# A projection of q, k and v with its rotation over swapped tiles, a two-deep layer norm, and GpSimd only splitting off the parts

### Which function is being tuned?

```python
h = _layernorm(x, axis=-1) * (1 + ca) + sa
# layer 0: 32 heads of 8, 8 key heads
Q = (x @ Wq.T).reshape(b, s, H, D)
K = (x @ Wk.T).reshape(b, s, KVH, D)
V = (x @ Wv.T).reshape(b, s, KVH, D)
def _apply_rope(x, cos, sin):
    return x * cos + _rotate_half(x) * sin
...
# layer 1: 16 heads of 16, 4 key heads, the same rotation, and then
q = q / jnp.linalg.norm(q, axis=-1, keepdims=True).clip(1e-12) * qk_temp[None]
k = k / jnp.linalg.norm(k, axis=-1, keepdims=True).clip(1e-12)
```

### What was edited?

The rows of q are put in another order: the first tile holds the first half of every head's features and the second tile the second half. So the swap of halves in the rotation is a swap of the two tiles: two multiplications per tile, and then one subtraction and one addition on VectorE. Both tiles are split together, in operations of 1024 columns. The layer norm gets two sets of buffers; mean and centring run two batches ahead, and the squares too. In layer 1 one set of lengths serves both q tiles; the inverse is taken of the squared length, and ScalarE takes the root while it spreads it. The orders of work on all engines are new. The order of the six pairs of parts changes, so that parts that stand several times are stored by one command. The attention of layer 0 reads the new layout. GpSimd only does the subtractions that split off the parts.

Lines that go out stand in the kernel above; of the projection only what comes in is shown.

```diff
-PAIRS6 = [(0, 0), (0, 1), (1, 0), (1, 1), (0, 2), (2, 0)]
+PAIRS6 = [(0, 0), (0, 1), (0, 2), (1, 0), (1, 1), (2, 0)]
+RUNS = [(0, 3), (3, 5), (5, 6)]
...
+        RING = 2
...
+        QSTORES, KSTORES = (1, 1) if unit else (5, 3)
+        shape = [[P, DT, S], [KV, S]]
+        rot = [[sb(pre + f"rot_{x}{u}", shape[t]) for t, x in enumerate("qk")] for u in range(2)]
+        rot_sin = [sb(pre + f"rot_sin_{x}", shape[t]) for t, x in enumerate("qk")]
+        rest = [sb(pre + f"rest_{x}", shape[t]) for t, x in enumerate("qk")]
+        parts = [[sb(pre + f"parts_{x}{u}", [shape[t][0], PARTS] + shape[t][1:], BF16) for t, x in enumerate("qk")]
+                 for u in range(2)]
...
+        ps_x = [ps(pre + "ps_q", [P, DT, S]), ps(pre + "ps_kv", [P, S])]
...
+        norm = Norm(k, pre + "ln", sb, ps, L.n, SA, CA, RING)
...
+                def store_q(b, u):
+                    sp.wait_ge(s_p3, 2 * b + 3)
+                    src, done = parts[u][0], s_out[u][0]
+                    if unit:
+                        sp.dma_start(qs[ds(b, 1), :, :, :, :].rearrange("o p (t d) h n -> (o d h) (p t) n", t=DT),
+                                     src[:, :, :, :].rearrange("r p t n -> r (p t) n")).then_inc(done, 16)
+                        return
+                    to = qs[ds(b, 1), :, :, :].rearrange("o (r t d) h n -> t (o d h) r n", t=DT, d=L.HD // DT)
+                    for part, (lo, hi) in enumerate(RUNS):
+                        if hi - lo == 1:
+                            sp.dma_start(qs[ds(b, 1), lo * L.HD:hi * L.HD, :, :].rearrange("o (t d) h n -> (o d h) t n", t=DT),
+                                         src[:, part, :, :]).then_inc(done, 16)
+                            continue
+                        for t in range(DT):
+                            one = src[:, part, t, :].rearrange("p (o n) -> p o n", o=1).broadcast_to([P, hi - lo, S])
+                            sp.dma_start(to[t, :, lo:hi, :], one).then_inc(done, 16)
+                def store_k(b, u):
+                    sp.wait_ge(s_p3, 2 * b + 4)
+                    src, done = parts[u][1], s_out[u][1]
+                    if unit:
+                        sp.dma_start(ks[ds(b, 1), :, :, :, :].rearrange("o p d g n -> (o d g) p n"),
+                                     src[:, :, :]).then_inc(done, 16)
+                        return
+                    for lo, hi in RUNS:
+                        sp.dma_start(ks[ds(b, 1), lo * L.HD:hi * L.HD, :, :].rearrange("o (r d) g n -> (o d g) r n", d=L.HD),
+                                     src[:, 0:hi - lo, :]).then_inc(done, 16)
+                def one(b, u, _):
+                    store_q(b, u)
                     sp.wait_ge(s_vpad, b + 1)
                     sp.dma_start(vs[ds(L.G * b, L.G), :, :].rearrange("g p n -> p g n"),
                                  vpad[u][:, :, :, :].rearrange("p g q n -> p g (q n)")).then_inc(s_vout[u], 16)
+                    store_k(b, u)
...
+                def product_q(b, u, t):
+                    if t == 0:
+                        pe.wait_ge(norm.s_h, b + 1)
+                        wait(pe, s_xread, 2 * b - 1)
                     for c in range(DT):
+                        mm = pe.matmul(ps_x[0][:, t, :], wq[:, c, t * P:(t + 1) * P], h[:, u, c, :],
+                                       start=(c == 0), stop=(c == DT - 1))
+                    mm.then_inc(s_x if t else s_first, 1)
+                def product_kv(b, u):
+                    wait(pe, s_xread, 2 * b)
+                    wait(pe, s_vT, b)
+                    for c in range(DT):
+                        mm = pe.matmul(ps_x[1][:, :], wkv[:, c, :], h[:, u, c, :], start=(c == 0), stop=(c == DT - 1))
+                    mm.then_inc(s_x, 1)
...
+                def head_sums(b, t):
+                    pe.wait_ge(s_sq, 2 * b + t + 1)
+                    wait(pe, s_unit, 2 * (b - 1) + t + 1)
                     for q in range(QT):
+                        dst, tile = ps_n[t][:, q * HEADS[t]:(q + 1) * HEADS[t]], slice(q * P, (q + 1) * P)
+                        if t == 0:
+                            for c in range(DT):
+                                mm = pe.matmul(dst, sq[0][:, c, tile], head_of[0][:, 0:HEADS[0]],
+                                               start=(c == 0), stop=(c == DT - 1))
+                        else:
+                            mm = pe.matmul(dst, sq[1][:, tile], head_of[1][0:KV, 0:HEADS[1]], start=True, stop=True)
...
+                def one(b, u, _):
+                    if exists(b):
+                        product_q(b, u, 0)
+                    if exists(b + 1):
+                        norm.pe_var(pe, b + 1, 1 - u)
+                    if exists(b):
+                        product_q(b, u, 1)
+                    if unit and exists(b - 1):
+                        over_rows(b - 1, 0)
+                    if exists(b + 1):
+                        norm.pe_spread(pe, b + 1, 1 - u)
+                    if exists(b + 2):
+                        norm.pe_mean(pe, b + 2, u)
+                    if exists(b - 1):
+                        if unit:
+                            head_sums(b - 1, 1)
+                        turn_v(b - 1)
+                    if exists(b):
+                        product_kv(b, u)
+                        if unit:
+                            head_sums(b, 0)
+                    if unit and exists(b - 1):
+                        over_rows(b - 1, 1)
+                norm.pe_mean(pe, 0, 0)
+                norm.pe_mean(pe, 1, 1)
+                norm.pe_var(pe, 0, 0)
+                norm.pe_spread(pe, 0, 0)
...
+                def over_tiles(a):
+                    return a.rearrange("p (o n) -> p o n", o=1).broadcast_to([P, DT, S])
+                def turn_q(b, u, t):
+                    if t == 0:
+                        dve.wait_ge(s_first, b + 1)
+                        wait(dve, s_rest, 2 * b - 3)
+                        wait(dve, s_rot[0], b)
+                    else:
+                        dve.wait_ge(s_x, 2 * b + 1)
+                    dve.tensor_tensor(rot[u][0][:, t, :], ps_x[0][:, t, :], cos[0][:, :], ALU.mult)
+                    last = dve.tensor_tensor(rot_sin[0][:, t, :], ps_x[0][:, t, :], sin[0][:, :], ALU.mult)
+                    if t:
+                        last.then_inc(s_xread, 1)
+                def add_q(b, u):
+                    dve.wait_ge(s_xread, 2 * b + 1)
+                    dve.tensor_tensor(rot[u][0][:, 0, :], rot[u][0][:, 0, :], rot_sin[0][:, 1, :], ALU.subtract)
+                    dve.tensor_tensor(rot[u][0][:, 1, :], rot[u][0][:, 1, :], rot_sin[0][:, 0, :],
+                                       ALU.add).then_inc(s_rot[0], 1)
+                def turn_k(b, u):
+                    n, half = 2 * b + 1, KV // 2
                     dve.wait_ge(s_x, n + 1)
+                    wait(dve, s_rest, n - 3)
+                    wait(dve, s_rot[1], b)
+                    dve.tensor_tensor(rot[u][1][:, :], ps_x[1][0:KV, :], cos[1][0:KV, :], ALU.mult)
+                    dve.tensor_tensor(rot_sin[1][0:half, :], ps_x[1][half:KV, :], sin[1][half:KV, :], ALU.mult)
+                    dve.tensor_tensor(rot_sin[1][half:KV, :], ps_x[1][0:half, :], sin[1][0:half, :],
                                       ALU.mult).then_inc(s_xread, 1)
+                def invert(b, t):
+                    n = 2 * b + t
+                    dve.wait_ge(s_sum, n + 1)
+                    dve.tensor_scalar(bounded[t][:, :], ps_n[t][:, 0:QT * HEADS[t]], 1e-24, None,
+                                      ALU.max).then_inc(s_bounded, 1)
+                    dve.wait_ge(s_bounded, n + 1)
+                    wait(dve, s_wide, n - 1)
+                    dve.reciprocal(inv[t][:, :], bounded[t][:, :]).then_inc(s_inv, 1)
+                def to_unit(b, u, t):
+                    dve.wait_ge(s_over, 2 * b + t + 1)
+                    if t == 0:
+                        last = dve.scalar_tensor_tensor(out=rot[u][0][:, :, :], in0=rot[u][0][:, :, :],
+                                                        scalar=temp[:, 0:1], in1=over_tiles(ps_n[0][:, :]),
                                                         op0=ALU.mult, op1=ALU.mult)
                     else:
+                        last = dve.tensor_tensor(rot[u][1][:, :], rot[u][1][:, :], ps_n[1][0:KV, :], ALU.mult)
                     last.then_inc(s_unit, 1)
+                def one(b, u, _):
+                    if exists(b):
+                        turn_q(b, u, 0)
+                    if exists(b + 1):
+                        norm.dve_invert(dve, b + 1)
+                    if exists(b):
+                        turn_q(b, u, 1)
+                        add_q(b, u)
+                    if unit and exists(b - 1):
+                        to_unit(b - 1, 1 - u, 0)
+                    if exists(b + 1):
+                        norm.dve_scale(dve, b + 1, 1 - u)
+                    if exists(b + 2):
+                        norm.dve_centre(dve, b + 2, u)
```

(198 more changed lines are left out.)

178 lines of the change are left out of this document (40 added, 138 removed).

### Where does the old version spend its time?

How to read it: one execution, slowest core, us unless ns; L and a number is a source line. 1 busy time by engine, 2 the same in 40 slices (tenths; PEclk the granted TensorE clock), 3 DMA queues, 4 the chain that set the end, 5 groups by cost and what they waited for, 6 DMA issues and landing times. The chain is left out here.

```text
span 3011.9 us, 51244 instructions
## 1 busy us (share of the span) xinstructions
PE 2394.3 (79%) x16627; PEld 1602.8 (53%) x16656; DVE 1561.2 (52%) x1977; ACT 1273.8 (42%) x2309; POOL 778.2 (26%) x1029
## 2 busy tenths in 40 slices
PE   6758888888887699998847545479699699999971
PEld 4421222222223377775635434357577599999971
DVE  2548888888884433326737601043243355555544
ACT  1326888888883244333410034312344343443420
POOL 1330000000000222222320000000372266656646
PEclk9778999999999799998868767796699799999985
DMA  3441111111112100001258576623020222222214
GB/s 136 116 144 44 58 59 59 59 59 59 59 59 88 43 1 0 0 20 34 60 95 106 66 107 109 108 95 147 31 77 35 84 74 72 76 76 73 73 54 146
DMA packets 150650, 215.47 MB, mean 72 GB/s; under 512 B 27592, under 2 KB 108520, under 8 KB 145896
## 3 DMA queue, kind: packets, MB, share of 16 engines
q1 hardware_dynamic: 144384, 197.01, 25.6%
q0 software_dynamic: 6144, 16.79, 1.8%
HBM read 123.40 MB, written 89.52 MB: 71 GB/s over the span
## 5 line engine op out<-in xcount | busy, mean ns | idle before, releaser
L1158 DVE TENSOR_REDUCE att_top<-att_ps_m 128x2 f32<-128x1024 f32 x512 | 602.9, 1220 | 110.6 <-PE att_ps_m L997 110.6
L1132 ACT ACTIVATE att_prob<-att_ps_s 128x512 f32<-128x512 f32 x1024 | 528.6, 603 | 106.7 <-PE att_ps_s L1013 106.6
L1013 PE MATMUL att_ps_s<-att_qx,att_kx 51*128 51x512 bf16 x1024 | 293.1, 381 | 79.7 <-ACT att_prob L1132 79.6
L2166 POOL TENSOR_TENSOR exp_hid_low<-exp_hid,exp_hid_high 128x256 fp32r<-128x256 f32 x320 | 242.6, 778 | 208.1 <-DVE exp_hid_high L2203 208.1
L1024 PE MATMUL att_ps_o<-att_prob,att_v 128*32 128x512 f32 x2048 | 273.6, 606 | 0.1
L2203 DVE CAST exp_hid_high<-exp_hid 128x256 fp32r<-128x256 f32 x320 | 189.9, 610 | 96.5 <-ACT exp_hid L2136 95.4
L997 PE MATMUL att_ps_m<-att_kx,att_qx 48*128 48x512 bf16 x1024 | 201.1, 389 | 24.1 <-DMA att_v<-v_rows 17.1
L1013 PEld LDWEIGHTS att_ps_s<-att_qx,att_kx 51*128 51x128 bf16 x1024 | 78.7, 94 | 244.7 <-ACT att_prob L1132 210.8
L125 PE MATMUL exp_ps_h<-exp_x_low,exp_w_high 128*128 128x256 f32 x640 | 183.1, 286 | 0.0
L126 PE MATMUL exp_ps_h<-exp_x_high,exp_w_low 128*128 128x256 f32 x640 | 183.0, 286 | 0.0
L127 PE MATMUL exp_ps_h<-exp_x_high,exp_w_high 128*128 128x256 f32 x640 | 182.9, 286 | 0.0
(11 more groups left out here) (276 smaller groups left out, 5359.3 us busy)
## 6 DMA issues: line engine op xcount, KB each, us to landing
o_rows<-att_o SPq DMA_DIRECT2D x96, 256.0 KB, 2.1
q_parts<-prj_parts SPq DMA_DIRECT2D x144, 128.0 KB, 1.9
exp_w<-in_exp_w SPq DMA_DIRECT2D x16, 1024.0 KB
att_qx<-q_parts SPq DMA_DIRECT2D x128, 96.0 KB
max_qx<-q_parts SPq DMA_DIRECT2D x48, 256.0 KB
att_qx<-q_parts SPq DMA_DIRECT2D x48, 256.0 KB
expert_rows<-row_zero SPq DMA_DIRECT2D x42, 256.0 KB, 3.1
exp_rows<-expert_rows SPq DMA_DIRECT2D x42, 256.0 KB
```

What stands on the lines that cost most here:

```text
L1013: pe.matmul(ps_s[bank(kt, i)][:, :], kx[u][lo:lo + ROWS_S, kt * P:(kt + 1) * P], qx[u][lo:lo + ROWS_S, jj, :], start=True, stop=True).then ...
L1132: act.activation(prob[:, kt % 2, HEADS[h], :], ps_s[bank(kt, h)][:, :], ACT.Exp, scale=SCALE).then_inc(s_prob, 1)
L1158: dve.tensor_reduce(top[w][:, :, m:m + 1], ps_m[m % RING][:, :, :], AX.X, ALU.max).then_inc(s_top, 1)
L2166: pool.tensor_tensor(hid2[v][1][:, f, :], hid[f % KEEP][:, :], hid2[v][0][:, f, :].bitcast(FP32), ALU.subtract).then_inc(s_hid_low, 1)
```

### What were the times without the change?

| | us |
|---|---|
| time, median of 3 runs (lowest, highest) | 3013.96 (3000.91, 3015.52) |
| the profiled execution's own time | 3013.69 |
| its span in the profile | 3011.9 |
| busy in the span: PE, DVE, ACT, POOL | 2394.3, 1561.2, 1273.8, 778.2 |
| first multiplication by a sine to the last store's issue, layer 0 | 57.8 to 214.55 |
| the same, layer 1 | 1368.52 to 1531.40 |

### What did the forecast say?

It took a ring of hand-offs to bound layer 0's projection and TensorE, busy for most of each batch, layer 1's. Sum: 3014 - 44 (layer 0) - 28 (layer 1) + 6 (start-up, drain) = 2948 us, range 2922 to 2982.

### Faster or slower?

Change in run time: -2.7%.

The kernel took 2931.33 us after the change (median of 4 runs, 2922.78 to 2933.79) against 3014.36 us before: a ratio of 0.9729 with a 95% interval of 0.9696 to 0.9763. The profiled execution took 2931.41 us, its span 2929.6 us.

The account below looks back on a forecast made before the run.

Parts of the forecast that it names:

- a ring of hand-offs between the engines: Layer 0 projection: no engine is full; the next product waits on mean through shift, 19.6 us from batch to batch.
- The saving in layer 0: Layer 0 projection: seven periods falling from 19.6 to about 13.3 us save some 44 us.
- The ring's remaining sum: Layer 0 after the change: deviation, rotation, scale, shift, square, splitting into parts and 0.9 us of hand-offs, about 13.3 us.
- 16.5 us per batch: Layer 1 projection: about 15 us of TensorE work at full clock plus some lost clock, down from 20.5 us.
- 28 us saved: Layer 1 projection: seven periods at 16.5 instead of 20.5 us.
- 6 us for start-up and drain: Loss against the gain: second batch's mean and centring ahead of the loop, and a longer drain in layer 1.
- Layer 1's waits for shift, squares and variance: Layer 1 projection: these TensorE waits go, along with one spread over rows of about 1 us.
- VectorE's removed operation: Projection: VectorE loses one of four 0.69 us operations per q tile, on the ring only in part.
- Stores: Ends of the projection phases: fewer store commands carry the same bytes, so each end stays about as it is.
- The way to slower: ScalarE's order puts both GpSimd passes, 4.6 us, into the ring with store waits: 16 batches 1.3 us longer, 3035 us; 0.03.

### Why was the prediction right, and where it was not?

The time lay in the range (2931.33 us for 2948 forecast, 2922 to 2982), and the direction and the place were right: the two projection stages lost 40.5 and 39.5 us, together 80.1 of the 82.3 us by which the span fell. The main cause in layer 0 is the layer norm that runs a batch ahead; in layer 1 it is this lead together with the rest of the new projection, and neither alone. Point by point:

- **Layer 0: a ring of hand-offs between the engines sets the period, and a layer norm that runs a batch ahead breaks it. Right.** This lead (two sets of buffers; mean, centring and squares a batch earlier) is the main cause there. With the lead alone in the old projection the stage fell from 182.9 to 133.4 us; with the new projection but without the lead it took 180.4 us. TensorE's granted clock in this loop went with it, from 0.79 to 1.00 with the lead alone; the prediction gave the clock no part in layer 0.
- **The saving in layer 0 was put at 44 us less some start-up; 40.5 us came. That they lie so close is in part luck.** It was seven times 19.6 less 13.3 us. The 19.6 us was one batch; the mean of the seven was 20.1 before. After the change it was 14.3 instead of 13.3.
- **The ring's remaining sum, 13.3 us. Mis-sized twice, in opposite directions.** Its members were right: with ScalarE's first part, GpSimd's remainder, ScalarE's second part, k's first part, deviation, rotation, scale, shift and square it closes at 11.5 us when q's additions are free of collisions (measured with GpSimd's last subtraction of layer 0 cut to 8 columns). The splits had been put too high (1.03 us for 1.2, the remainder 2.13 for 2.3), and the 0.9 us of hand-offs do not show. But the sum had q's additions at 0.69 us, and beside GpSimd's subtractions they take up to 2.29 us. TensorE then waits some 3 us for the shift and falls to half clock. This costs 3.1 us per batch (14.6 against 11.5), 17.9 us of the stage. With that subtraction cut the whole change takes 124.5 us in layer 0, 8.9 less than the lead alone in the old projection; as it stands it takes 9.0 us more. The lead alone, whose GpSimd operations have half the columns, has additions of at most 1.51 us in that loop. The trace of the kernel before showed the sign of it, in the last batch of layer 0:

```profile
198.50 1.15 POOL L640 TENSOR_TENSOR prj_parts<-prj_rest,prj_parts 64x512 bf16<-64x512 f32 x1
...
198.69 1.50 DVE L488 TENSOR_TENSOR prj_rot<-prj_rot,prj_rot_sin 128x512 f32<-128x512 f32 x1
```

- **Layer 1: 16.5 us per batch, 15 of TensorE work and some lost clock. The work was right, the lost clock wrong.** The steady period is 14.9 us with TensorE 100% busy at full clock, and eight more matmuls per batch lengthen it by their own 0.9 us. The term "28 us saved" less its part of the 6 us for start-up and drain was too small; 39.5 us came, and this step is most of the 17 us by which the forecast was too long. The clock is not a loss to be kept as an allowance: before, 2 us of waits per batch stood in TensorE's order, and the granted clock of the loop was 0.88. With waits of 1.5 to 3.8 us (2.1 on average) put back into the new order the clock was 0.88 again, the period went from 14.9 to 19.0 us on average and the stage from 153.4 to 180.6 us. Here, once the last wait went, the lost clock went with it.
- **Layer 1's waits for shift, squares and variance were said to go. Wrong as a reason.** The lead alone, which serves these waits, left that stage at 192.2 us (192.9 before): the wait for the squares was replaced by one for the inverse lengths, which the prediction did not have. Without the lead the new projection took 210.9 us. Only both together take the last wait away: 153.4 us. That is the cause in layer 1. Of the new projection, the one chain of lengths for both q tiles, with some 6 us of other matmuls between its ends, is the likely part, because the wait that took over was for those lengths; no run shows it by itself.
- **VectorE's removed operation, one of four per q tile, counts only in part. Right, but in another place.** The prediction had it on layer 0's ring. Put back, it cost 0.8 us in layer 0, which is within the scatter of that stage, and 7.7 in layer 1, of 80.
- **Start-up and drain, 6 us. Wrong.** From load to first product the stages became 1.3 and 1.8 us shorter, and from the last product of k and v to the next phase they stayed within 0.7 us. The second batch's mean and centring run beside the first batch's ring.
- **Stores: right.** The ends of the stages stayed as they were, with 72 store commands for q and k instead of 216 and the same bytes.
- **The way to slower, both GpSimd passes of a batch on the ring together with waits for stores, did not come about.** GpSimd's last subtraction did reach layer 0's ring, as the collision, but with 3.1 us per batch against the 7.8 us that the lead alone takes off a period of 20.3.

The Trainium skill, page "GPSIMD Engine Reference", section "8. Key points", says that GpSimd shares its SBUF interfaces with VectorE and contends with VectorE instructions that have two SBUF inputs. The trace agrees: the additions, with two inputs in SBUF, took up to 2.29 us beside GpSimd's subtraction, and 0.69 us where none ran. The Trainium skill, page "TensorE: Matmul & The Clock Gate", Part 1, "The HAM clock gate", says that a gate sets TensorE's clock to 1.2 or 2.4 GHz by how busy it has been; the trace agrees in that matmuls behind a wait put into TensorE's order took 0.92 us each in one round (2.77 for three), where they take 0.47 in the kernel without it (1.88 for four).

### What carries over to other kernels?

Take the wait that ends last out of an engine's order, and then look for the one that stands behind it: a lead of the layer norm by one batch was worth 49.5 us in the layer where the layer norm held the ring, and 0.7 us in the layer where a wait of nearly the same length, for the inverse lengths, stood behind it. Where TensorE's waits are short but come in every round, price them with the half clock that can follow them, and ask whether the change removes the last one; here, where it did, the granted clock went from 0.88 to 1.00. When GpSimd's operations get longer, look at which VectorE operations between two SBUF tiles run at that moment: beside 2.12 us of GpSimd an addition of 0.69 us took up to 2.29, beside 1.15 us up to 1.51.

### What did the runs show of the hardware that was not expected?

- A VectorE addition with both inputs in SBUF that began while a GpSimd subtraction ran ended only behind it (2.25 us instead of 0.69, ending 0.56 us behind GpSimd's). The one that began first was not slowed: with GpSimd's last subtraction cut, an addition that began 0.01 us ahead of GpSimd's remainder kept 0.68 us, and the remainder took 2.67 us instead of 2.13. Multiplications of q by a table, with one input in PSUM, kept their 0.66 to 0.69 us throughout the loop of layer 0.
- In five rounds of layer 0's loop, rounds with a collision and rounds at half clock alternated: one with additions of 2.25 and 1.64 us, then one with products of 3.77 us for 1.97, in which GpSimd was done before the additions came.
- Waits of 1.5 to 3.8 us in each round of layer 1, 2.1 on average, brought the granted clock from 1.00 to 0.88, and the mean period up by 4 us. Equal waits did not act alike: behind one of 1.72 us the matmuls ran at half speed, behind one of 1.71 us, a round later, at full speed.
